# VectorE makes a round's second result ahead of the merge in seven woven steps

**Profile.** The page is one execution under the profiler, slowest core; times in us unless marked ns, Lnnn a source line. Parts: engine busy times, 40 slices in busy tenths (PEclk is TensorE's granted clock), DMA queues, the critical chain, the costliest instruction groups (busy, mean ns, idle before and its releaser), DMA issues.

```text
span 1640.4 us, 25775 instructions
## 1 busy us (share of the span) xinstructions
PE 1574.4 (96%) x7792; PEld 1320.6 (81%) x7792; DVE 1178.3 (72%) x2731; ACT 1004.6 (61%) x2952; POOL 1017.8 (62%) x1038
## 2 busy tenths in 40 slices
PE   8988999999999999999999999999999999999996
PEld 6877887888888887878888888787887778788885
DVE  5524887888777788877888888787866667667435
ACT  5436777777776776767777777665545445454212
POOL 1347786877776787767877778573254545546314
PEclk9999999999999999999999999999999999999998
DMA  8976555555646655765656555463133242442302
GB/s 293 314 273 215 170 174 156 167 162 153 185 148 203 194 158 163 224 198 149 188 148 178 148 181 156 144 196 115 49 128 125 94 141 78 142 141 90 108 1 103
DMA packets 174169, 260.51 MB, mean 159 GB/s; under 512 B 15568, under 2 KB 132432, under 8 KB 174032
## 3 DMA queue, kind: packets, MB, share of 16 engines
q1 hardware_dynamic: 174032, 258.86, 50.3%
HBM read 169.67 MB, written 89.13 MB: 158 GB/s over the span
## 4 chain that ended last, share of the span: by engine, by line
PE 61%; DVE 12%; ACT 8%; POOL 6%; issue 5%; DMA 5%; SPq 1%; ACTq 0%; DVEq 0%; POOLq 0%
PE ps L665 17%; PE ps L726 14%; PE ps L802 10%; PE ps L821 5%; PE ps L713 4%; PE ps L640 4%; DVE pair_value_mid L1157 3%; PE ps L680 3%; ACT pair_value_late L917 3%; DMA code_sb_late<-codes 2%; PE ps L700 2%; ACT pair_value_mid L917 2%; POOL hid L1381 2%; DVE probs L1172 1%; PE ps L682 1%
## 5 line engine op out<-in xcount | busy, mean ns | idle before, releaser
L665 PE MATMUL ps<-xc,wc 128*128 128x512 f32 x1680 | 438.2, 399 | 30.2 <-DVE c_sb L1087 18.4
L665 PEld LDWEIGHTS ps<-xc,wc 128*128 128x128 f32 x1680 | 306.1, 189 | 96.8 <-issue 33.6
L726 PE MATMUL ps<-wo_parts,o_parts 128*128 128x512 f32 x1536 | 375.4, 393 | 7.2 <-issue 7.1
L726 PEld LDWEIGHTS ps<-wo_parts,o_parts 128*128 128x128 f32 x1536 | 289.0, 189 | 71.6 <-issue 9.8
L802 PE MATMUL ps<-x_parts,ffn_w 128*128 128x512 f32 x1344 | 309.6, 389 | 0.0
L802 PEld LDWEIGHTS ps<-x_parts,ffn_w 128*128 128x128 f32 x1344 | 252.1, 188 | 52.3
L948 ACT ACTIVATE probs<-probs,neg_max 128x128 f32<-128x128 f32 x512 | 198.7, 392 | 101.7 <-DVE neg_max L1177 101.7
L1381 POOL TENSOR_TENSOR hid<-hid_f,hid 128x512 fp32r<-128x512 f32 x56 | 102.0, 1841 | 252.5 <-ACT hid L832 252.5
L1381 POOL TENSOR_TENSOR wo_parts<-wo_raw,wo_parts 128x512 fp32r<-128x512 f32 x64 | 94.4, 1475 | 166.5 <-ACT wo_parts L832 166.5
L1087 DVE TENSOR_TENSOR acc<-ps,acc 128x512 f32<-128x512 f32 x240 | 158.0, 679 | 47.3 <-PE ps L726 39.2
L1381 POOL TENSOR_TENSOR q_parts<-qk_raw,q_parts 128x512 fp32r<-128x512 f32 x128 | 177.1, 1389 | 17.1 <-ACT q_parts L832 16.6
(11 more groups left out here) (81 smaller groups left out, 2621.2 us busy)
## 6 DMA issues: line engine op xcount, KB each, us to landing
qk_scr<-c_sb SPq DMA_DIRECT2D x160, 256.0 KB, 3.2
qk_raw<-qk_scr SPq DMA_DIRECT2D x64, 640.0 KB, 4.5
v_parts<-v_scr SPq DMA_DIRECT2D x192, 128.0 KB, 2.9
ffn_w<-ffn_parts SPq DMA_DIRECT2D x21, 1024.0 KB, 8.5
w_raw<-w_units SPq DMA_DIRECT2D x40, 512.0 KB, 5.0
v_scr<-v_stage SPq DMA_DIRECT2D x32, 512.0 KB, 4.8
wo_raw<-w_o SPq DMA_DIRECT2D x64, 256.0 KB, 3.8
ffn_parts<-w_split_late SPq DMA_DIRECT2D x49, 256.0 KB, 2.8
```

Of the source, the lines that this page charges most:

```text
L665: mm = nc.tensor.matmul(to, wc[:, slot, s, k, :], xc[:, slot, m, k, :], start=(slot in (0, 1, 3) and k == 0 and n == 0), stop=(k == 1 and ...
L726: mm = nc.tensor.matmul(Y, o_half(n, tt)[:, s, h, :], wo_parts[:, (HQ * gq + h) % WO_RING, m, :], start=(h == 0 and k == 0), stop=(h == HQ ...
```

**Starting point.**

| what | us |
|---|---|
| median of 3 runs (1639.09 to 1648.14) | 1641.27 |
| profiled execution, its own time | 1642.42 |
| span of its profile | 1640.4 |
| TensorE (PE) busy | 1574.4 (96%) |
| VectorE (DVE) busy | 1178.3 (72%) |
| PE idle until DVE had made a result of a round (14 times, longest 2.8) | 18.4 |
| PE idle until ScalarE (ACT) had copied a bank (11 times, longest 2.8) | 10.5 |
| DVE merges of the mid chunks (105 copies, mean 1290 ns) | 135.4 |
| DVE idle ahead of these merges, of which 22.5 until ACT had written the pair values | 25.1 |

**Computes.**

```python
q = (x @ wq.T).reshape(B, N, 32, 128).transpose(0, 2, 1, 3)   # k, v likewise with 8 heads
s = einsum('bhgnd,bhmd->bhgnm', q, k) / sqrt(128)             # masked: m <= n, n - m < 64
o = softmax(s) @ v
x = layernorm(x + o @ wo.T)
Wg, Wu, Wd = NF4_CODE[codes] * absmax                         # blocks of 64 share one absmax
x = layernorm(x + (silu(x @ Wg.T) * (x @ Wu.T)) @ Wd.T)
```

**Modification.** In a step whose last place holds slot 5 of a round, the addition that makes C22 stands behind slot 4 and ahead of the merge and of the outputs' addition (`add_y`), and no longer behind them. No operation is added or taken away, and the order of the other engines' programs is as it was.

```diff
+EARLY = {p_: p_ // SLOTS for (n_, i_), p_ in PLACED.items() if i_ == 4 and p_ % SLOTS == 5}
...
                 if slot == 1:
                     dve.wait_ge(product_done, p + 1)
                     combine(r, C11, 0, 1)
-                if slot == 5:
+                if slot == 5 and p not in EARLY:
                     combine(r, C22, 0, 3)
...
                     placed(3)
+                    if PLACED.get((n, 4)) in EARLY:
+
+                        combine(EARLY[PLACED[n, 4]], C22, 0, 3)
                     if n in MID_STEPS:
                         merge(MID_CHUNK[n])
                     if 0 <= n - 2:
                         add_y(n - 2, 1)
                     placed(4)
```

**Predicted.** The matrix engine, busy 96% of the span, was taken to bound the woven steps. 10.0 us of waits plus 4.5 us of slow projections made 14.5, cut to 13 for later waits: 1628 us, 1623 to 1636 in 8 of 10.

**Effect.** Change in run time: -0.79%.

| | kernel before | kernel after |
|---|---|---|
| median, us | 1641.59 (6 runs, 1639.09 to 1648.14) | 1630.64 (6 runs, 1627.59 to 1630.94) |
| profiled execution, its own time, us | 1642.42 | 1630.94 |
| span of its profile, us | 1640.4 | 1628.9 |

The ratio is 0.9921, with a 95% interval of 0.9901 to 0.9941: the kernel became faster by 0.6 to 1.0%.

What follows compares the result with a forecast made beforehand.

Steps and rivals of the forecast that it cites:

- gaps in five: Ahead of the seventh product in five of seven changed steps: 11.5 us of matrix engine waits, all predicted to go.
- strongest way to a slower kernel: Merge 0.68 us later in seven steps delays the probabilities' halves, matrix engine waits 0.7 us more each: 1646 us; slower 0.02.
- The wait that remains: Projection behind the seventh product, its bank freed by the outputs' addition: 0.5 us left in each long case, 10.0 us saved.
- The clock term: Three projections behind long gaps, 4.46 us against 2.88 behind a short one: losses of about 1.5 us each vanish, 4.5 us.
- What is given back later: Later waits on VectorE may take back some of the 14.5 us sum, leaving 13.

**Why the prediction was right.**

The main cause of the measured outcome: the matrix engine no longer waits ahead of the seventh product of a round, which overwrites the bank that the addition of the second result reads, in five of the seven changed steps. Those waits were 2.75, 1.63, 2.75, 1.63 and 2.74 us, 11.5 us in all; the total that the engine waits for results of a round fell from 18.4 to 7.0 us. The forecast was 1628 us; the kernel went from 1641.59 to 1630.64 us, ratio 0.9921 (0.9901 to 0.9941). That the wait is the cause was shown by putting it back alone: with VectorE in the new order and the matrix engine held ahead of the seventh product until the outputs' addition was done, the kernel took 1638.21 us. In the woven part, the stretch of the attention steps in which the change acts (870.64 us before, 856.65 after), 9.96 of the 13.99 us that the change had brought were lost again.

- **Five steps gain and two do not.** The prediction counted seven changed steps by the placement rule (6, 14, 22, 30, 38, 46 and 54), and gaps in five. Measured in this order by matching rows: 3.52, 1.79, 0, 3.52, 1.80, 0 and 3.32 us. With the addition early in steps 6, 30 and 54 alone the kernel took 1630.85 us, and the woven part became 10.18 us shorter, close to what these three give in the whole change (10.36).
- **The addition costs nothing in its new place.** Predicted from the order of ScalarE's program: its copy of the fifth product comes ahead of the last pair values. In step 30 the addition of 0.69 us fills the 0.66 us in which VectorE waited, and the merge begins 0.66 us behind the operation on the row maximum in both traces. The forecast's strongest way to a slower kernel was a merge delayed by 0.68 us in each of the seven steps. Only five of them have a merge, it is as far behind the operation on the row maximum as before in all five (0.66 us in three, 1.38 to 1.39 us in two), and none of the seven steps lost time.
- **The wait that remains was put at 0.5 us and is 0.7.** In the three long cases the projection behind the seventh product waits 0.70, 0.67 and 0.67 us for its bank, 2.04 us in all where 1.5 was said. So 9.5 of the 11.5 us stay saved, not 10.0.
- **The clock term was put at 4.5 us and is 4.4.** The prediction expected three projections behind long gaps to lose the 1.5 us that they had taken too long. Product and projection behind the three long gaps took 6.16, 6.15 and 5.91 us and now take 4.59, 4.62 and 4.62: 1.57 + 1.53 + 1.29 = 4.39 us. Two of these projections in the kernel before, behind products of 1.71 us (step 6) and 2.90 us (step 54):

```profile
257.81 4.45 PE L726 MATMUL ps<-wo_parts,o_parts 128*128 128x512 f32 x12
...
1039.17 3.01 PE L726 MATMUL ps<-wo_parts,o_parts 128*128 128x512 f32 x12
```

So in step 54 the time was lost in the product and not in the projection. Behind the gap of step 30 the mean granted clock of 12 us was 0.86 of full speed, so that part of the stretch ran at the lower of the two levels, 1.2 GHz instead of 2.4; after the change it is 1.00. The sum is partly luck: the term was read from one execution, and with only steps 14, 22, 38 and 46 changed one of the three unchanged long gaps, 2.72 us, was followed by 4.49 us and not by some 6.15. The granted clocks of all executions bear the size out: the mean is 0.9911 in 20 runs of the kernel before and 0.9937 in the six after, and 0.0026 of 1640 us is an estimate of 4.3 us, over the whole kernel. The stretches of step 30 follow, start and end, busy time (and count) of each engine, granted clock, DMA. Before:

```profile
645.40:657.40 12.00, 12.00 (x53) 9.99 (x54) 9.54 (x27) 4.63 (x16) 9.60 (x12) 0.86 0.70 174
```

After:

```profile
637.60:649.60 12.00, 11.33 (x57) 9.33 (x57) 10.41 (x26) 7.34 (x27) 11.67 (x15) 1.00 0.57 148
```

- **What is given back later: the size came out by luck.** The sum was 14.5 us, and 1.5 were taken off for later waits on VectorE. The woven part gained 13.99 us, and 1.60 us were lost behind it, but by the clock: a projection behind a 2.05 us wait took 4.58 us, where it took 3.00 us behind a 2.06 us wait before. The wait was there already; only its cost changed, and in six traces, one of each kernel that ran, it was slow in two. Later waits on VectorE did grow by 1.6 us, in the feed-forward half (8.8 us instead of 7.2). A slow group of matmuls of the same worth in the trace before (7.34 us where others took 5.7) hid that. No run shows that the change makes these waits longer: with steps 6, 30 and 54 alone they were 6.7 us.

The Trainium skill, page "Trainium Architecture — The Big Picture", section "What this means for kernel authors", says that an operation of TensorE does not hold up a copy of VectorE unless a semaphore stands between them. The traces agree for the other direction, the matrix engine and an addition of VectorE: with the same new order of VectorE the woven part takes 856.65 us without the extra wait and 866.61 with it.

**What to carry to other kernels.**

Where an engine with a fixed order makes several results, look at who reads each one next: the one that the bounding engine needs first goes ahead of long work that nobody waits for, best into time in which the engine waits anyway. The price of a gap on the matrix engine is read from the rows behind it as well as from the gap: a wait of 2.75 us cost up to 1.6 us more in the two operations that followed, though not each time. Once a wait is taken away, look for the next one of the same engine at the same place; here the projection's bank took back 0.7 us of each 2.75.

**What had not been expected of the hardware.**

The same wait does not always cost the clock. Six traces were read: before, after, and the four kernels that changed a part or put the wait back. Waits of 2.7 to 2.8 us ahead of a product for results of VectorE were followed by a slow stretch in 10 of 12 cases, waits of 2.12 to 2.14 us in 4 of 6, the wait of 2.05 to 2.08 us of one projection near the end of attention in 2 of 6, and waits of 1.72 to 1.97 us for VectorE in the feed-forward half in 2 of 12. Behind the waits of 1.63 us and less for a result of a round no product was slow (at most 1.63 us). But the length alone does not decide it: two waits for ScalarE's copy stand ahead of the woven part in every trace, and the one of 2.55 to 3.10 us was followed by a slow stretch in 5 of 6 (5.75 to 5.97 us for 18 matmuls that took 4.36 in the sixth), the one of 2.61 to 2.66 us in 1 of 6 (2.23 us for a product that took 1.61 to 1.63). Step 30 shows the same: with 2.72 us in the kernel where only steps 14, 22, 38 and 46 were changed, the granted clock stayed at 1.00:

```profile
645.50:657.50 12.00, 12.00 (x60) 10.19 (x61) 10.41 (x31) 5.61 (x19) 9.65 (x12) 1.00 0.76 207
```

In the kernel with the wait put back, 2.12 us in the same step brought 0.86:

```profile
643.40:655.40 12.00, 12.00 (x52) 9.97 (x53) 9.36 (x25) 5.26 (x19) 10.21 (x13) 0.86 0.49 120
```

What decides it was not tried. The Trainium skill, page "TensorE: Matmul & The Clock Gate", section "What's actually happening", says that the clock is set by how busy the engine has been recently. The traces agree in so far as every slow stretch of the woven part stands behind a wait.

Each such loss is worth about 1.5 us here, and it accounts for most of the spread between executions. The granted clock of every run of the kernel before was recorded: the fastest of the 20, 1637.38 us, has a mean of 0.994, and the slowest, 1647.59 us, 0.988. The 0.006 between them are 9.8 us of 1640 (an estimate), and the two times differ by 10.2. The six runs of the kernel after lie in two groups, at 1627.6 to 1628.0 us with clocks of 0.994 and 0.995, and at 1630.5 to 1630.9 us with 0.993 and 0.994. That these groups too differ by clock losses is likely, but the recorded clocks, rounded to steps worth 1.6 us, do not settle it.
